# Splitting fc1's 192 channels 128 and 64 instead of 96 and 96, with the 64-channel tails on two partition halves

### What is the reference?

```python
def moe(x):                       # E=4 experts, 48 hidden each, best 2
    xt = x.reshape(b, h * w, c)
    logits = einsum('bsc,ec->bse', xt, router_w) + router_b
    combine = normalised_top2(softmax(logits))
    hmid = gelu(einsum('bsc,ehc->bseh', xt, fc1_w) + fc1_b)
    return einsum('bseh,ech->bsc', hmid * combine[..., None], fc2_w) + einsum('bse,ec->bsc', combine, fc2_b)
def spiking(x):                   # lif steps over the 32 images
    s1 = lif(x @ W1.T + b1)       # 768 hidden; v += (x - v) / 2; spike at v >= 1, then reset
    return lif(s1 @ W2.T + b2)
x = x + moe(group_norm(x))
x = x + spiking(group_norm(x))
```

### What was edited?

The channels are split 128 and 64. `xT` has 128 partitions: columns 0 to 1023 hold channels 0 to 127 of the 8 tiles; 512 further columns hold channels 128 to 191, of two tiles in partitions 0 to 63 and of two others in partitions 64 to 127. fc1 works on four tiles in a step (slots 0 and 2). The bias comes from a matmul of its own for each bank, fp32r, from constant rows that hold a high and a low part. The statistics of the 64 channels lie in two halves, so the group average takes four matmuls instead of one.

```diff
-            def fc1(i, p):
-                if p == 0:
+            def fc1(i, quad):
+
+                if quad == 0:
                     pe.wait_ge(xhat_ready, i + 1)
-
-                if PAIRS * i + p >= 2:
-                    pe.wait_ge(gelu_done, PAIRS * i + p - 1)
+                if i == 0 and quad == 0:
+                    pe.wait_ge(bias_ready, 1)
+
+                if PAIRS * i + 2 * quad >= 2:
+                    pe.wait_ge(gelu_done, PAIRS * i + 2 * quad)
                 cols = xT[i % COL_RING]
+                rows = [slice(TAIL * b, TAIL * b + TAIL) for b in range(2)]
+                for b in range(2):
+                    nc.tensor.matmul(f1_ps[b][:, 0:2 * CE], ones_r[rows[b], :], fc1_bias[rows[b], :],
+                                     start=True, stop=False)
                 for a in range(2):
-                    tile = slice(P * (2 * p + a), P * (2 * p + a) + P)
-                    nc.tensor.matmul(f1_out[p % 2][:, a, :], cols[0:CUT, 0, tile], fc1_w[0:CUT, 0, :],
-                                     start=True, stop=False)
-                    last = nc.tensor.matmul(f1_out[p % 2][:, a, :], cols[:, 1, tile], fc1_w[:, 1, :],
-                                            start=False, stop=True)
-                last.then_inc(fc1_done, 1)
+                    tile = slice(S + P * (2 * quad + a), S + P * (2 * quad + a) + P)
+                    for b in range(2):
+                        nc.tensor.matmul(f1_out[b][:, a, :], cols[rows[b], tile], fc1_tail[rows[b], :],
+                                         start=False, stop=False)
+                for b in range(2):
+                    for a in range(2):
+                        j = 4 * quad + 2 * b + a
+                        last = nc.tensor.matmul(f1_out[b][:, a, :], cols[:, P * j:P * j + P], fc1_main[:],
+                                                start=False, stop=a == 1)
+                    last.then_inc(fc1_done, 1)
...
-                nc.tensor.matmul(gn1_out, gmean[:], stat1[:].rearrange("p g k -> p (g k)"),
-                                 start=True, stop=True).then_inc(gn1_done, 1)
+                for g in range(2):
+                    for part in range(2):
+                        last = nc.tensor.matmul(gn1_out[:, 2 * g:2 * g + 2], gmean[:, part, g, :], stat1[:, part, :],
+                                                start=part == 0, stop=part == 1)
+                last.then_inc(gn1_done, 1)
...
-                    if slot < 4 and 0 <= i < T:
-                        fc1(i, slot)
+                    if slot in (0, 2) and 0 <= i < T:
+                        fc1(i, slot // 2)
...
-                place = xT[i % COL_RING][0:CUT, g, :]
+                place = xT[i % COL_RING][:, S * g:S + HALF_S * g]
...
-                for h in range(2):
-                    half = slice(S // 2 * h, S // 2 * h + S // 2)
-                    last = nc.vector.bn_stats(bn1[:, g, h, :], cols[0:CUT, g, half])
+                for h in (0, 1) if g == 0 else (2,):
+                    last = nc.vector.bn_stats(bn1[:, h, :], cols[:, HALF_S * h:HALF_S * h + HALF_S])
...
+            nc.scalar.activation(ones_r[:], ones[:], ACT.Identity)
+            act.wait_ge(first_in, 16 * FIRST_LOADS)
+            nc.scalar.activation(fc1_bias[:], bias_raw[:], ACT.Identity).then_inc(bias_high, 1)
...
+                if i == -1:
+
+                    dve.wait_ge(bias_high, 1)
+                    for row in (32, 96):
+                        last = nc.vector.tensor_tensor(fc1_bias[row:row + 32, :], bias_raw[row:row + 32, :],
+                                                       fc1_bias[row:row + 32, :].bitcast(F32), ALU.subtract)
+                    last.then_inc(bias_ready, 1)
```

More of the change, by code:

```diff
@@ L87, in gn2_slots, with spiking_moe_kernel @@
     return (4, 4, 7) if i < images else (5, 5, 7) if i == images else (0, 2, 3)
-def spiking_moe_kernel(nc, x_cols, x_rows, fc1_cat, fc1_b, router_b, fc2_rows, fc2_b, w1_t, b1, w2_t, b2,
+def spiking_moe_kernel(nc, x_cols, x_rows, fc1_cat, fc1_bias2, fc2_rows, fc2_b, w1_t, b1, w2_t, b2,
                        identity, group_mean, group_mask, out):
     P = 128
-    T, CUT, _, S = x_cols.shape
-    C = x_rows.shape[3]
-    TILES = S // P
+    T, _, TILES, C = x_rows.shape
+    S = TILES * P
     PAIRS = TILES // 2
     TAIL = C - P
-    E = router_b.shape[0]
+    HALF_S = S // 2
+    E = fc2_b.shape[0]
     HID = C // E
@@ L127, in spiking_moe_kernel @@
         ident = sb("ident", [P, P])
-        gmean = sb("gmean", [CUT, CUT])
+        gmean = sb("gmean", [P, 2, 2, P])
         gmask = sb("gmask", [P, 2, GROUPS])
         ones = sb("ones", [P, P])
-        fc1_w = sb("fc1_w", [CUT + 1, 2, CE])
+        fc1_main = sb("fc1_main", [P, CE])
+        fc1_tail = sb("fc1_tail", [P, CE])
+        bias_raw = sb("bias_raw", [P, 2 * CE])
+        fc1_bias = sb("fc1_bias", [P, 2 * CE], F32R)
+        ones_r = sb("ones_r", [P, P], F32R)
         fc2_main = sb("fc2_main", [P, C])
@@ L142, in spiking_moe_kernel @@
         half_b2 = sb("half_b2", [P, C])
-        xT = [sb(f"xT{r}", [CUT + 1, 2, S]) for r in range(COL_RING)]
+        xT = [sb(f"xT{r}", [P, S + HALF_S]) for r in range(COL_RING)]
         xs = [sb(f"xs{r}", [P, TILES, C]) for r in range(ROW_RING)]
[L147 to L153, removed]
+        bn1 = sb("bn1", [P, 3, 6])
+        stat1 = sb("stat1", [P, 2, 2])
+        gstat1 = sb("gstat1", [P, 2, 2])
+        square1 = sb("square1", [P, 2])
+        var1 = sb("var1", [P, 2])
+        rstd1 = sb("rstd1", [P, 2])
+        shift1 = sb("shift1", [P, 2])
         logits = sb("logits", [P, TILES, E])
@@ L213, in spiking_moe_kernel @@
         f2_out = [b[:, 0:2 * C].rearrange("p (a c) -> p a c", a=2) for b in f2_ps]
-        gn1_out = f2_ps[1][0:CUT, 2 * C:2 * C + 4]
+        gn1_out = f2_ps[1][:, 2 * C:2 * C + 4]
         first_in = sem("first_in")
@@ L222, in spiking_moe_kernel @@
         ones_set = sem("ones_set")
+        bias_cleared = sem("bias_cleared")
+        bias_high = sem("bias_high")
+        bias_ready = sem("bias_ready")
         constants_set = sem("constants_set")
@@ L264, in spiking_moe_kernel @@
         dve_landed = sem("dve_landed")
-        FIRST_LOADS, SECOND_LOADS, WARM_UP = 7, 9, 12
+        FIRST_LOADS, SECOND_LOADS, WARM_UP = 10, 9, 12
         block = ctx.enter_context(nc.Block())
@@ L276, in load_cols @@
                     sp.wait_ge(fc1_done, PAIRS * (i - COL_RING) + PAIRS)
-                sp.dma_start(xT[r][0:CUT], x_cols[i]).then_inc(cols_loaded[r], 16)
+                sp.dma_start(xT[r][:], x_cols[i]).then_inc(cols_loaded[r], 16)
             def load_rows(i):
@@ L288, in _ @@
                 (gmean[:], group_mean),
-                (fc1_w[0:CUT, 0, :], fc1_cat[0:CUT]), (fc1_w[0:CUT, 1, :], fc1_cat[CUT:C]),
-                (fc1_w[CUT:CUT + 1, 1, 0:C], fc1_b),
-                (fc1_w[CUT:CUT + 1, 1, C:CE], router_b.rearrange("(a e) -> a e", a=1)),
+                (fc1_main[:], fc1_cat[0:P]), (fc1_tail[0:TAIL], fc1_cat[P:C]), (fc1_tail[TAIL:P], fc1_cat[P:C]),
                 (ident[:], identity), (gmask[:], group_mask),
@@ L294, in _ @@
                 sp.dma_start(dst, src).then_inc(first_in, 16)
+            sp.wait_ge(bias_cleared, 1)
+            for row in range(0, P, 32):
+                sp.dma_start(bias_raw[row:row + 1, :], fc1_bias2).then_inc(first_in, 16)
             load_cols(1)
@@ L472, in _ @@
                         warm_up(WARM_UP)
-                        pe.wait_ge(ones_set, 2)
                     for q, n in plan["lif2"].get((i, slot), []):
@@ L637, in channel_means @@
                 dve.wait_ge(gn1_done, i)
-                land(f"agg1 {g}", nc.vector.bn_aggr(stat1[:, g, :], bn1[:, g, :, :].rearrange("p h s -> p (h s)")))
+                land(f"agg1 {g}", nc.vector.bn_aggr(stat1[:, g, :], bn1[:, 2 * g:2 + g, :].rearrange("p h s -> p (h s)")))
             def channel_mean_squares(i):
@@ L711, in low @@
                 nc.vector.tensor_tensor(x1n_lo[:, cols], values[:, 0, cols], x1n[:, 0, cols].bitcast(F32), ALU.subtract)
-                nc.vector.tensor_tensor(x1n[TAIL:P, 1, cols], values[TAIL:P, 1, cols],
-                                        x1n[TAIL:P, 1, cols].bitcast(F32), ALU.subtract).then_inc(lo_ready, 1)
+                nc.vector.tensor_tensor(x1n[0:TAIL, 1, cols], values[0:TAIL, 1, cols],
+                                        x1n[0:TAIL, 1, cols].bitcast(F32), ALU.subtract).then_inc(lo_ready, 1)
             def compare_logits(i):
@@ L830, in _ @@
             nc.vector.memset(ones[:], 1.0).then_inc(ones_set, 1)
-            for r in range(COL_RING):
-                last = nc.vector.memset(xT[r][CUT:CUT + 1, 1, :], 1.0)
-            last.then_inc(ones_set, 1)
+            nc.vector.memset(bias_raw[:], 0.0).then_inc(bias_cleared, 1)
             for i in range(-2, ITERATIONS):
                 t, s = i - 1, i - 2
+                if i == -1:
[4 more added lines that the diff above has]
+                    last.then_inc(bias_ready, 1)
```

(17 more changed lines are left out.)

### Where does the old version spend its time?

One profiled execution on the slowest core, in us unless ns is written; L12 is line 12 of the kernel. 1 busy time (PEld: TensorE's weight loads), 2 busy tenths in 40 slices (PEclk: granted clock), 3 DMA queues, 4 the chain that ended last, 5 costly groups with the idle time before them and its releaser, 6 DMA issues.

```text
span 577.4 us, 12304 instructions; the slowest of 8 cores (571.1 to 577.4 us)
## 1 busy us (share of the span) xinstructions
PE 558.7 (97%) x3838; PEld 546.5 (95%) x3838; DVE 521.2 (90%) x1703; ACT 367.8 (64%) x927; POOL 313.6 (54%) x492
## 2 busy tenths in 40 slices
PE   6889999999999999999999999999999999999995
PEld 6779999999999999999999999999999999999895
DVE  5648899999999999999999999999999999979776
ACT  2456775777767576776757667775757777675641
POOL 1327746675555567655556766555566655555620
PEclk8779999999999999999999999999999999999998
DMA  8933334423234343313434331333434132121000
GB/s 219 211 86 111 110 110 111 124 64 83 90 110 124 111 124 87 98 51 111 124 110 124 108 105 36 103 118 109 124 110 125 58 80 98 55 69 62 9 8 20
DMA packets 15740, 56.18 MB, mean 97 GB/s; under 512 B 2743, under 2 KB 8252, under 8 KB 12604
## 3 DMA queue, kind: packets, MB, share of 16 engines
q1 hardware_dynamic: 15676, 55.40, 33.9%
HBM read 52.25 MB, written 3.15 MB: 96 GB/s over the span
## 4 chain that ended last, share of the span: by engine, by line
PE 86%; DVE 4%; SPq 3%; DMA 2%; issue 2%; POOL 1%; ACT 1%; POOLq 0%; DVEq 0%
PE f_ps L374 15%; PE f_ps L375 14%; PE f_ps L334 13%; PE f_ps L336 13%; PE lif_ps L420 9%; PE lif_ps L436 7%; PE t_ps L360 4%; PE t_ps L361 4%; SPq L305 2%; DMA xT<-x_cols 2%; PE misc_ps L385 2%; PE f_ps L420 2%; POOL mixed L954 1%; DVE bn L631 1%; PE misc_ps L394 1%
## 5 line engine op out<-in xcount | busy, mean ns | idle before, releaser
L954 POOL TENSOR_TENSOR mixed<-gelu,mixed 128x192 f32<-128x192 f32 x256 | 138.2, 572 | 27.1 <-DVE mixed L774 27.0
L334 PE MATMUL f_ps<-fc_w,xT 96*128 96x196 f32 x512 | 130.5, 336 | 3.9 <-ACT xT L511 2.2
L374 PE MATMUL f_ps<-fc_main,hT_main 128*128 128x192 f32 x512 | 130.0, 335 | 0.6 <-ACT hT_tail L522 0.3
L336 PE MATMUL f_ps<-fc_w,xT 97*128 97x196 f32 x512 | 129.2, 333 | 0.0
L375 PE MATMUL f_ps<-fc_tail,hT_tail 68*128 68x192 f32 x512 | 125.9, 327 | 0.0
L938 POOL TENSOR_TENSOR rstd<-var,minus_half 128x2 f32<-128x2 f32 x32 | 22.4, 701 | 187.4 <-DVE var L705 187.4
L334 PEld LDWEIGHTS f_ps<-fc_w,xT 96*128 96x128 f32 x512 | 90.9, 193 | 5.5 <-ACT gelu L506 2.8
L336 PEld LDWEIGHTS f_ps<-fc_w,xT 97*128 97x128 f32 x512 | 93.1, 193 | 0.0
L375 PEld LDWEIGHTS f_ps<-fc_tail,hT_tail 68*128 68x128 f32 x512 | 91.0, 191 | 0.0
L631 DVE BATCH_NORM_STATS2 bn<-xT 96x6 f32<-96x512 f32 x128 | 79.9, 676 | 11.0 <-DMA xT<-x_cols 11.0
L374 PEld LDWEIGHTS f_ps<-fc_main,hT_main 128*128 128x128 f32 x512 | 84.3, 191 | 4.1 <-issue 3.3
(11 more groups left out here) (103 smaller groups left out, 1131.6 us busy)
## 6 DMA issues: line engine op xcount, KB each, us to landing
xT<-x_cols SPq DMA_DIRECT2D x32, 768.0 KB, 7.4
xs<-x_rows SPq DMA_DIRECT2D x32, 768.0 KB, 4.8
out<-result SPq DMA_DIRECT2D x32, 96.0 KB, 4.3
w_raw<-w_t SPq DMA_DIRECT2D x1, 576.0 KB
u<-w_t SPq DMA_DIRECT2D x1, 384.0 KB
u<-w_t SPq DMA_DIRECT2D x2, 192.0 KB
fc_w<-fc_cat SPq DMA_DIRECT2D x2, 73.5 KB
fc_main<-fc_rows SPq DMA_DIRECT2D x1, 96.0 KB
```

What stands on the lines that cost most here:

```text
L334: nc.tensor.matmul(f1_out[p % 2][:, a, :], cols[0:CUT, 0, tile], fc1_w[0:CUT, 0, :], start=True, stop=False)
L336: last = nc.tensor.matmul(f1_out[p % 2][:, a, :], cols[:, 1, tile], fc1_w[:, 1, :], start=False, stop=True)
L374: nc.tensor.matmul(f2_out[p % 2][:, a, :], hT_main[:, tile], fc2_main[:], start=True, stop=False)
L954: last = nc.gpsimd.tensor_tensor(mixed[i % 2][:, j, 0:C].rearrange("p (e u) -> p e u", e=E), gelu[i % 2][:, j, :].rearrange("p (e u) -> p ...
```

### What were the times without the change?

| | |
|---|---|
| median of 3 runs | 577.23 us |
| profiled execution | 579.19 us, its span on the slowest core 577.4 us |
| spans of the 8 cores | 571.1 to 577.4 us |
| granted TensorE clock | 0.981 to 0.987 |
| TensorE matmul busy | 558.7 us, 97% |
| VectorE busy | 521.2 us, 90% |
| ScalarE busy | 367.8 us, 64% |
| GpSimd busy | 313.6 us, 54% |
| fc1 matmuls | L334 and L336, 512 instructions each |
| channel statistics, L631 | 128 x 676 ns |
| normalisation of `xT`, L511 | 64 x 1244 ns |
| first group norm matmul, L348 | 64 instructions |

### What was predicted before the run?

The prediction took TensorE to bound the kernel and priced the change in its time alone: 577.2 - 12 (fc1) + 18 (group average) + 1 (GELU wait) = about 584, shaded to 582 us, range 563 to 600.

### What happened to the run time?

Slower: a run takes 3.5% more time than it did.

| | before | after |
|---|---|---|
| median | 577.82 us (4 runs) | 598.30 us (4 runs) |
| ratio, after to before | | 1.0346 (95% interval 1.0311 to 1.0381) |
| profiled execution, span of the slowest core | | 596.83 us, 595.1 us |
| TensorE matmul busy | 558.7 us | 568.7 us, 96% |
| VectorE busy | 521.2 us | 509.2 us, 86% |

The change costs 20.5 us, 3.5%; between the two profiled executions, from which all lines here are read, the spans differ by 17.7 us (577.4 and 595.1). One execution of 621.96 us, disturbed on one die, enters the median but not the ratio.

A forecast was written before the change was run, and what follows sets the result against it.

The forecast's parts named there:

- The six added instructions of the average cost 18 us: First group norm: going from 2 matmul instructions to 8 adds 0.55 us an image, 18 us over 32 images.
- The halves need five places for eight tail instructions, because starts are in order: fc1 tails: if the partition halves overlap, 8 instructions need about 5 places, saving 0.50 us a step.
- Going to half the array and back costs 0.15 us a step: fc1 step on TensorE: switching from whole to half array and back was taken as 0.15 us a step.
- the 12 us predicted: fc1 on TensorE: 0.50 - 0.165 (bias) - 0.15 (switching) = 0.18 us saved a step, over 64 steps.
- The second step's wait for both GELUs is covered, about 1 us lost: Second fc1 step: one LIF piece mostly covers its wait for the first step's GELUs; about 1 us lost at first images.
- VectorE and ScalarE are not on the path: VectorE drops one statistics pass of four and ScalarE a quarter of the normalisation; neither was expected to change the time.
- The sum of 584 was shaded to 582: Whole kernel: the terms summed to about 584 us, and the forecast was set at 582 us.
- full overlap: fc1 tails, strongest way to be faster: halves overlap fully, saving four places a step; 32 us against 18, about 564 us.
- no cost of switching: fc1 steps: condition joined to the about 564 us case, that changing between whole and half array costs nothing.

### Why was the prediction right on the direction and wrong on the size?

The main cause of the 20.5 us: the first group norm's average over groups, one matmul before, became four, and with it two fp32 instructions became eight. With a single average put back in the changed kernel it took 578.9 us, 19.4 us less and level with the kernel before (ratio 1.001).

In what follows a step is fc1 for four tiles, 64 in the kernel, and a place is the 0.165 us from one fc1 instruction's start to the next. Images alternate between ones that carry the first spiking (LIF) layer and ones that carry the second.

- **The six added instructions of the average cost 18 us: right in kind, too small.** The prediction took 0.09 us for each, from another group of small matmuls. In the trace after, the eight and the delay behind them take 0.89 us, where the two took 0.19: 0.70 us an image, 22 us in 32 images. Their moving operand has two columns; they are spaced by the loads of their 128 stationary columns, 111 ns each. With the average issued four times in the kernel before, whose block has 96 columns, a load came every 84 ns and the kernel took 589.7 us, 12 us more: cheaper loads, and half of the images hid 0.23 us of them.
- **The halves need five places for eight tail instructions, because starts are in order: wrong.** They need four (starts in pairs 0.165 us apart; the tails take 0.76 us a step). Issued one half after the other they still take 0.86 us and the kernel 599.4 us; all on one half they take 1.42 us and the kernel 640.0 us. So the overlap is real and hardly depends on the order. This saves one place a step, 11 us, more than the prediction gave. TensorE: Matmul & The Clock Gate of the Trainium skill (Part 3, on packing small matmuls) says that matmuls on different row groups run concurrently; 0.76 against 1.42 us agrees. The same section has matmuls start in strict program order; the 0.86 us, where at least 1.15 us would be needed for that, does not agree.
- **Going to half the array and back costs 0.15 us a step: the step of the sum that failed most.** It costs about 0.44 us, 0.29 us more a step and 19 us in all: a step takes 2.57 us and its 13 places 2.14. By starts, 0.09 us lie before the bias, 0.12 in it beyond its place, 0.10 in the tails beyond four places and 0.13 in the first matmuls on the whole array. The sum hardly depends on what stands between: without the bias matmuls it is 0.41 us (2.39 us for 12 places), with everything on one half 0.44 us (3.41 us for 18). So it belongs to the one way in and the one way back. It eats two thirds of the 0.66 us that the overlap saves, and the bias takes another 0.165. A step of 2.57 us against 2.67 gains 0.10 us, 6 us in all and not the 12 us predicted. TensorEngine Tiling (Array Packing) of the Trainium skill, Key Properties, says that a change of tiling mode drains the engine; the 0.41 to 0.44 us a step agree with that.
- **The second step's wait for both GELUs is covered, about 1 us lost; VectorE and ScalarE are not on the path: wrong.** At the first images TensorE waits 5.5 us for GELUs, against 1.6 before. And with the one average put back, the 6 us of fc1 do not arrive at the end. In every image with the second LIF layer TensorE then waits for the GELUs of the first step, 0.39 us. They stand in ScalarE's order behind a squaring that waits for VectorE's residual. In every image with the first LIF layer, the LIF piece behind the first step waits for VectorE, which makes the low parts of its split input. Sparing TensorE another 0.18 us a step by leaving the bias out (11.5 us in all) brought only 3.6 us with one average, where the wait for the GELUs grew to 0.56 us, and 5.2 us with four, where the wait for the low parts grew from 0.24 to 0.58 us. VectorE and ScalarE take up what TensorE is spared.
- **The sum of 584 was shaded to 582.** By TensorE's measured own time it is 577.8 + 22 - 6 = 594. Of the 4.5 us that are left, waits in the steady part are about 3: two images take 1.20 us more, where own time says 1.00. The rest is not traced. The two largest errors were of opposite sign, and that is luck: switching cost 19 us more than was summed, and the overlap saved 11 us more. The average and the waits cost some 4 us more each. The range held 598.3 only because it reached to 600.

The way to be faster that the prediction named, full overlap, did come true, but the condition beside it, no cost of switching, did not.

What stays open: whether the order of ScalarE's squaring and GELUs alone would set the 6 us free was not tried, and neither was an average that costs fewer loads without leaving blocks out. That the 0.41 to 0.44 us are a cost of changing between half and whole array is read from three kernels that all go there and back once a step; none with a different number of changes was run.

### What carries over to other kernels?

Price a split of channels with everything that hangs on the layout: here the helper that combines statistics, with outputs two columns wide, cost more (22 us) than the large matmuls gained (6 us), because such tiny matmuls are spaced by their stationary loads. Halves of the array do run side by side, so packing should pay best in long runs on half the array, which was not tried; here, with eight tail instructions a step, the way there and back took 0.44 us, two thirds of what the packing saved. And where TensorE is 97% busy and VectorE 90%, count only part of a small gain on TensorE until the waits behind it are priced too.

### What did the runs show of the hardware?

- Small fp32 matmuls one after another are spaced by their weight loads: 111 ns for 128 stationary columns, 84 ns for 96, with 2 or 4 moving columns.
- Two 64-row fp32 matmul streams on different partition halves, into different banks, run side by side: 8 instructions in 0.76 us against 1.42 us on one half. Issued half by half they take 0.86 us, so the streams are not held to program order among themselves.
- A stretch on 64 rows between stretches on 68 to 128 rows takes 0.41 to 0.44 us more than its places of 0.165 us, there and back together, whether it holds 8 or 10 instructions and whether these use one half or both. Between 96, 97, 68 and 128 rows no such time is seen: pairs start every 0.33 us.
